# Order of two semaphore waits ahead of the even steps of a recurrent scan

## The edit

On VectorE, ahead of an even step, the wait on `x_bc` now comes before the wait on `clipped`. The semaphore counts one for each pair in place of two, and the two places that wait on it are scaled to that.

```diff
-                k1, k2, pairs = val(k - 1), val(k + 2), val(k * T + 2)
+                k1, k2, pairs = val(k - 1), val(k + 2), val(k * PAIRS + 1)
...
-                mm.then_inc(x_bc, 2)
+                mm.then_inc(x_bc, 1)
...
                     if first and t == 0:
                         dve.wait_ge(silu_done, 5)
+                    if t % 2 == 0:
+                        dve.wait_ge(x_bc, k * PAIRS + (t // 2 + 1))
                     if not (first and t == 0):
                         dve.wait_ge(clipped, k * T + t)
-                    if t % 2 == 0:
-                        dve.wait_ge(x_bc, k * T + (t + 1))
                     dve.scalar_tensor_tensor(out=w[:, :], in0=g[:, (t - 1) % RING, :], scalar=par[kp][:, 0, t:t + 1],
                                              in1=xb[t % XB][:, :], op0=ALU.mult, op1=ALU.add).then_inc(x_used, 1)
```

## The program it belongs to

```python
xr, gate = jnp.split(x @ W_in.T, 2, axis=-1)            # x: (4, 1024, 512)
xc = silu(causal_conv4(xr + t_emb[:, None, :]) + b_conv)
xn = layernorm(xc) * ln_g + ln_b
Bm, Cm, dt = jnp.split(xn @ W_xproj.T, 3, axis=-1)
dt = jnp.tanh(dt @ W_dt.T + b_dt) * 0.01
Ad = 1.0 - dt * jnp.tanh(A_log)
Bd = Bm * jnp.minimum(jnp.linalg.norm(xn, axis=-1, keepdims=True), 1.0)

def step(h, inputs):
    ad, bd, xt, ct = inputs
    h = jnp.clip(h * ad[:, :, None] + bd[:, :, None] * xt[:, None, :], -10.0, 10.0)
    yt = jnp.einsum('bd,bdh->bh', ct, h)
    return (h, yt)

y = scan(step) + D * xn
out = x + y * silu(gate) @ W_out.T
```

## Baseline

| what | value |
|---|---|
| median of 3 runs | 1553.72 us (1550.2 to 1553.88) |
| profiled execution: time, span | 1553.88 us, 1552.1 us |
| PE busy | 1456.6 us (94%) |
| VectorE (DVE) busy | 1341.1 us (86%) |
| ScalarE (ACT) busy | 977.9 us (63%) |
| GpSimd (POOL) busy | 919.7 us (59%) |
| multiply-add w, 1024 of them | 765.2 us, 747 ns each; 82.3 us idle before them |
| clip g, 1024 of them | 520.6 us, 508 ns each; 25.8 us idle before them |

### Profiler output for the unedited kernel

How to read it: one execution, slowest core, us unless ns; L and a number is a source line. 1 busy time by engine, 2 the same in 40 slices (tenths; PEclk the granted TensorE clock), 3 DMA queues, 4 the chain that set the end, 5 groups by cost and what they waited for, 6 DMA issues and landing times.

```text
span 1552.1 us, 31520 instructions
## 1 busy us (share of the span) xinstructions
PE 1456.6 (94%) x9824; PEld 887.1 (57%) x9824; DVE 1341.1 (86%) x2492; ACT 977.9 (63%) x2471; POOL 919.7 (59%) x793
## 2 busy tenths in 40 slices
PE   4468999999999999999999999999999999999884
PEld 4465666665555656655556666555566565554331
DVE  3218999999999999999999999999999999999993
ACT  3577667666676676666766766767766667675200
POOL 2235776667667766676677666666676666666111
PEclk8779999999999999999999999999999999999897
DMA  5213333333333333333333333333333323333300
GB/s 193 48 36 71 72 64 82 75 69 68 67 83 69 72 79 76 68 67 68 79 73 69 80 80 67 68 68 76 76 68 77 82 68 68 70 67 77 70 14 20
DMA packets 159920, 110.33 MB, mean 71 GB/s; under 512 B 74864, under 2 KB 142704, under 8 KB 159744
## 3 DMA queue, kind: packets, MB, share of 16 engines
q1 hardware_dynamic: 159872, 109.73, 31.9%
HBM read 32.10 MB, written 8.39 MB: 26 GB/s over the span
## 4 chain that ended last, share of the span: by engine, by line
PE 70%; DVE 14%; ACT 11%; issue 2%; POOL 1%; DMA 0%; SPq 0%; POOLq 0%; DVEq 0%; ACTq 0%
PE b_bank L338 22%; PE y_ps L378 12%; PE xb L363 9%; PE o_ps L401 8%; ACT taps L617 8%; DVE w L889 8%; PE a_bank L338 7%; DVE g L894 6%; PE o_ps L415 4%; PE a_bank L354 2%; ACT d_xn L631 2%; PE o_ps L394 2%; PE b_bank L426 1%; PE a_bank L426 1%; PE a_bank L447 1%
## 5 line engine op out<-in xcount | busy, mean ns | idle before, releaser
L889 DVE SCALAR_TENSOR_TENSOR w<-g,par,xb 128x512 f32<-128x512 f32 x1024 | 765.2, 747 | 82.3 <-PE xb L363 14.7
L894 DVE TENSOR_SCALAR g<-w 128x512 f32<-128x512 f32 x1024 | 520.6, 508 | 25.8
L338 PEld LDWEIGHTS b_bank<-x_t,w_in_s 128*128 128x128 f32 x2048 | 258.3, 198 | 89.6 <-issue 76.6
L617 ACT ACTIVATE taps<-b_bank,vec_s 128x128 f32<-128x128 f32 x1024 | 270.1, 411 | 47.7 <-PE b_bank L338 47.7
L338 PE MATMUL b_bank<-x_t,w_in_s 128*128 128x128 f32 x2048 | 284.6, 288 | 16.1 <-ACT taps L617 10.9
L378 PE MATMUL y_ps<-g,cw 128*32 128x512 f32 x2048 | 277.9, 615 | 5.6 <-DVE g L894 5.4
L401 PE MATMUL o_ps<-w_out_s,yg 128*128 128x512 f32 x512 | 278.5, 640 | 3.4 <-POOL yg L926 3.4
L221 POOL TENSOR_TENSOR cv<-taps 128x512 f32<-128x512 f32 x61 | 73.1, 1199 | 294.1 <-ACT xc L607 276.4
L363 PE MATMUL xb<-xs,uw 64*128 64x512 bf16 x1024 | 225.1, 436 | 20.5 <-DVE w L889 20.2
L363 PEld LDWEIGHTS xb<-xs,uw 64*128 64x128 bf16 x1024 | 73.0, 139 | 212.7 <-DVE w L889 102.0
L918 POOL TENSOR_TENSOR y_sum<-y_sum,d_xn 128x512 f32<-128x512 f32 x64 | 94.2, 1472 | 128.6 <-ACT y_sum L584 128.6
(11 more groups left out here) (105 smaller groups left out, 1643.0 us busy)
## 6 DMA issues: line engine op xcount, KB each, us to landing
xs<-parts SPq DMA_DIRECT2D x512, 128.0 KB
x_in<-x_d SPq DMA_DIRECT2D x32, 256.0 KB
x_gin<-x_d SPq DMA_DIRECT2D x32, 256.0 KB
uw<-u_turned SPq DMA_DIRECT2D x512, 4.0 KB
x_res<-x_d SPq DMA_DIRECT2D x32, 256.0 KB
out_d<-o_sb SPq DMA_DIRECT2D x32, 256.0 KB
w_in_s<-w_in_d SPq DMA_DIRECT2D x4, 512.0 KB, 7.7
w_in_s<-w_in_d SPq DMA_DIRECT2D x1, 2048.0 KB, 10.9
```

What stands on the lines that cost most here:

```text
L338: mm = pe.matmul(bank[:, TOK * s:TOK * s + TOK], w_in_s[:, c, col0 + chan(jh):col0 + chan(jh) + P], src[:, c, :], start=(c == 0), stop=(c ...
L617: last = act.activation(taps[quad][:, d, tap, :, HIST:HIST + T], b_bank[:, TOK * d:TOK * d + TOK].rearrange("p (b t) -> p b t", b=B), ACT. ...
L889: dve.scalar_tensor_tensor(out=w[:, :], in0=g[:, (t - 1) % RING, :], scalar=par[kp][:, 0, t:t + 1], in1=xb[t % XB][:, :], op0=ALU.mult, op ...
L894: dve.tensor_scalar(g[:, t % RING, :], w[:, :], LIM, -LIM, ALU.min, ALU.max).then_inc(clipped, 1)
```

## Forecast, written ahead of the run

TensorE was taken to pace the steady stretch, busy 1315.54 of 1325.00 us, so of some 50 us off VectorE's chain only 5 us there and 4 us in the last chunks count: about 9 us less, 1545 us, range 1530 to 1555.

## Measured

Run time went up by 3.8%.

With the change the kernel takes 1612.12 us (median; 1611.03 to 1614.73) against 1551.96 us before: ratio 1.0377, 95% interval 1.0352 to 1.0403. It is 60 us slower, where 9 us less was forecast.

The account below looks back on a forecast made before the run.

Parts of the forecast that it names:

- the change moves no work: At the semaphore on the pairs: halving its count was said to change no work.
- the pair's wait is passed while the clip runs: On VectorE's even steps: the pair's wait, long met, passes during the clip, saving about 0.1 us on 512 steps.
- the even gap shrinks to 0.03 us: Before even steps on VectorE: the idle time of about 0.14 us should shrink to the odd one, about 0.03 us.
- 5 us from the steady chunks: Between 155 and 1480 us: 5 us counted as saved, as nearly full TensorE can give back at most 9.5 us.
- 4 us from the last ones: Last two or three chunks, where TensorE has room: full saving, 16 even steps x 0.1 us x 2.5 chunks.
- VectorE's gaps do not set the chunk's length: Steady stretch: TensorE paces it, so not all of the some 50 us off VectorE's chain reaches the end.
- The rival that was named: VectorE's multiply-add waits at the pair, pairs come free 0.1 us later a few times per chunk: about 1560 us; slower 0.07.
- The odd and even gaps: On VectorE after the clip: about 0.03 us idle before an odd step, about 0.14 us before an even one.
- the reason given: Before even steps on VectorE: the extra 0.1 us is the second wait being worked off only after the clip.

Follow-up runs that it names:

- e3_padded: The kernel before with 62 met wait instructions a turn added to VectorE's loop body, order and count untouched: 1601.25 us, ratio 1.0307.
- e4_moved: The whole change, its loop body moved 112 instructions back by waits done once ahead of the loop, against the kernel before: 1569.55 us, ratio 1.0111.
- e1_order: Only the order of the two waits turned, count still two for each pair, against the kernel before: 1558.11 us against 1550.35, ratio 1.0031.
- e2_count: Only the semaphore's count changed to one for each pair, waits in the old order, against the kernel before: 1552.02 us against 1550.35, ratio 0.9993.

## Looking back

### Why the prediction was wrong

**The main cause is the fetching of VectorE's program.** The change made the body of VectorE's loop 62 instructions longer (229 to 291), and at its place in the program each of the 11 returns of the loop came with a fetch of instructions and a pause: 11 pauses of 3.2 to 5.4 us, 48.7 us, with 55 more packets of instructions (78 against 23). Before the change the kernel passed the same place in about 0.25 us, so 46 of the 58 us that the scan grew by stand there. A second part follows from it: behind the six longer pauses, in which TensorE was held up, its granted clock stood at 0.50 for 7 to 10 us, and VectorE then waited for TensorE nine times, 0.5 to 1.8 us each, 9.4 us together; behind the five shorter pauses the clock stayed at 1.00 and no such wait appears. That the slower clock made these waits is read from their place in time; no run separates the two. A third part is the turned order in the last four chunks, which took 176.5 us instead of 171.2 (175.3 with the order alone). Together the three make about 60 us (46 + 9.4 + 5.3), while the scan from first to last multiply-add grew from 1408.8 to 1467.0 us; it gained the rest back elsewhere. Padding the unchanged kernel's loop with 62 idle wait instructions a turn alone (e3_padded) gave 1601.25 us, again with 11 pauses, 3.27 to 5.45 us long, and the same 78 packets. Moving the changed loop 112 instructions further back, its 291 instructions untouched (e4_moved), took all pauses away (0.22 to 0.25 us at each return; 24 packets; 1410.2 us from first to last multiply-add, against 1408.8 before); that kernel took 1569.55 us, as the 112 instructions put ahead of the loop let the scan start 16 us later.

The pauses stand at the branch back and nowhere else: in the one at 525.8 us the branch is recorded at 525.70 us (0.06 us long) and VectorE's next instruction at 531.10. Two packets of instructions move inside each, the other three of the five behind it. That they are VectorE's program is read from the padding, which lengthened that program alone and brought the same 55 packets more. How much of its program VectorE keeps, and why the body of 291 instructions was fetched again where it stood and not 112 instructions further back, no run shows.

**Wrong step: the change moves no work.** The prediction said that halving the count changes no work, and it took the diff for a mere reordering. Inside this loop wait values are computed by register operations: the trace has 73 of them a turn before and 105 after, most of them 0.040 us long. The value for the pair's wait had been the same expression as that for the wait between multiply-add and clip; scaled, it no longer was, and with the turned order the clip's wait, carried by a register operation on all 384 even steps before, stood in an instruction of its own on 360 of them. The price of these instructions themselves is next to nothing: the scaled count alone, 32 more instructions a turn, gave a ratio of 0.9993 (0.9977 to 1.0009; means 1550.8 against 1552.1 us). What they cost is the length that they add to the loop body.

**Wrong step: the pair's wait is passed while the clip runs, and the even gap shrinks to 0.03 us.** The prediction took VectorE's idle time between a clip and the multiply-add of an even step (the even gap) to be 0.1 us too long on all 512 even steps, because the wait on the pair (the two `xb` that TensorE makes at a time) stood behind that on the clip. Inside the loop the even gap went only from 0.123 to 0.104 us (medians). The recorded order is not the written one. In the change the pair's wait is written first and the clip's last; in the trace the clip's is an instruction of its own in front (at 756.468 us) and the pair's is carried by the multiply-add (at 756.534), on 360 of the 384 even steps of the loop. Outside the loop before, with the pair's wait written last, it is the pair's that stands in front (at 1494.887 us, while the clip runs). So with the change it is still the clip's wait that VectorE works off after the clip. In the eight chunks outside the loop, 128 of the 512 even steps, the written order of before had been the good one (even gap 0.04 us), and the change raised it to 0.10 us. The order alone made the kernel 1.0031 times as long (1.0014 to 1.0047).

**Wrong step: 5 us from the steady chunks, 4 us from the last ones.** These were what the prediction let through to the end of some 50 us on VectorE, as TensorE was nearly full in the steady chunks and has room in the last ones. A steady chunk took 44.2 us before, with the order alone and with the changed loop moved, although the even gaps were shorter by 0.019 x 16 = 0.3 us a chunk; what they gave, VectorE lost elsewhere (inside the loop the mean clip rose from 506 to 517 ns with the changed loop moved, 32 x 11 ns = 0.35 us a chunk; why is open). That VectorE's gaps do not set the chunk's length was in the argument, and held; what sets it was not settled. In chunks 29 and 30, near the end, the saving came with the wrong sign: 42.5 and 41.9 us before, 43.8 and 42.6 us with the order alone.

**Missed: the way to the slower side.** The rival that was named, VectorE waiting at the pair in a few steps of every chunk, with 1560 us, did not show: with the order alone no gap in chunks 3 to 26 was over 0.4 us. The loss came once a turn, from a place that the prediction had not looked at.

**What held.** The odd and even gaps were read rightly from the rows, for the chunks inside the loop, and the reason given, something still worked off after the clip, fits the kernel before, the changed one, the order alone and the count alone: 0.03 to 0.04 us where the clip's wait rides on the multiply-add, 0.10 where it stands alone as a wait (medians in e1_order and with the change), 0.12 where it rides on a register operation (before and e2_count).

### What to carry to other kernels

Read a diff of waits as a diff of instructions. Before a wait inside a loop is moved or rescaled, count the engine's records from one branch back to the next and look at which instruction carries which wait: here the scaled count alone took a turn from 229 to 261, the order alone to 259, both to 291, and the wait that was written first was, on 360 of 384 even steps, the one that came last. Look too at wait values that share one expression: here one register operation served two waits on 384 steps, and scaling one of them made it two. When a loop gets slower by a constant a turn, look for idle time called issue at the return and for a rise in the instruction queue's packets (here 3.2 to 5.4 us a return, and 78 packets against 23); the same body at another place in the program (291 records moved: no pause, 24 packets), or a shorter one (261: none, 23 packets), tells fetching from the cost of the instructions themselves.

### What was not expected of the hardware

The pauses alternate: 5.3 us, then 3.3 us, turn by turn, in the changed kernel, and from the third pause on in the padded one too. In the longer ones of the changed kernel (5.3 to 5.4 us) the two packets of instructions start 1.0 to 1.1 and 3.0 us after the branch, in the shorter ones 0.2 to 0.5 and 1.0 to 1.1 us. Why is open. A wait-only instruction with two waits that are already met takes VectorE about 0.1 us (in e4_moved 11.0 us for 112 of them, 0.098 us from one start to the next), but spread behind running multiply-adds, 62 more instructions a turn (e3_padded) left the gaps of the ordinary steps as they were (median even gap 0.123 us, as before).
